# Attention kernel: the order of the engines' steps ahead of the second pair of heads, and where the image norms are computed

**Profile.** One profiled execution on the slowest core, in us unless ns is written; L12 is line 12 of the kernel. 1 busy time (PEld: TensorE's weight loads), 2 busy tenths in 40 slices (PEclk: granted clock), 3 DMA queues, 4 the chain that ended last, 5 costly groups with the idle time before them and its releaser, 6 DMA issues.

```text
span 142.8 us, 3200 instructions; the slowest of 8 cores (140.9 to 142.8 us)
## 1 busy us (share of the span) xinstructions
PE 134.6 (94%) x1262; PEld 102.9 (72%) x1262; DVE 91.8 (64%) x172; ACT 89.9 (63%) x189; POOL 72.7 (51%) x108
## 2 busy tenths in 40 slices
PE   7899999985999989999999999999999999999992
PEld 7799743553577667787787778877877887888760
DVE  0007898899457859885866867777777734072652
ACT  4056488965494967867858849849849765730250
POOL 8088297697589455453550740830921720847110
PEclk9999999999599999999999999999999999999997
DMA  4899711066700000000000000000000000000000
GB/s 104 194 266 268 253 37 25 8 169 170 211 5 2 5 0 0 5 0 0 5 0 0 0 5 0 0 5 0 0 5 0 0 7 0 0 0 5 0 2 23
DMA packets 6237, 6.35 MB, mean 44 GB/s; under 512 B 1587, under 2 KB 5630, under 8 KB 6222
## 3 DMA queue, kind: packets, MB, share of 16 engines
q1 hardware_dynamic: 5934, 5.86, 15.1%
q10 hardware_dynamic: 288, 0.28, 0.6%
HBM read 4.69 MB, written 0.08 MB: 33 GB/s over the span
## 4 chain that ended last, share of the span: by engine, by line
PE 68%; DVE 11%; DMA 8%; SPq 7%; ACT 3%; issue 2%; DVEq 0%
PE val_ps L1087 19%; PE val_ps L1088 18%; PE val_ps L1090 16%; DMA c_rows<-in_ctx 8%; PE val_ps L1113 4%; PE sc_ps L1067 3%; SPq L397 3%; DVE aug L689 3%; PE max_ps L1029 3%; DVE mx L764 3%; SPq L408 2%; DVE p_hi L330 2%; DVE p_lo L333 2%; SPq L424 1%; PE val_ps L1038 1%
## 5 line engine op out<-in xcount | busy, mean ns | idle before, releaser
L1087 PE MATMUL val_ps<-aug,p_hi 128*128 128x269 f16 (+1 forms) x234 | 64.6, 279 | 0.1
L1088 PE MATMUL val_ps<-aug,p_hi 128*128 128x269 f16 (+1 forms) x234 | 64.3, 278 | 0.0
L1090 PE MATMUL val_ps<-aug,p_lo 128*128 128x269 f16 x216 | 60.0, 278 | 0.0
L621 ACT ACTIVATE p_hi<-sc_ps 128x1024 f16<-128x1024 f32 (+1 forms) x40 | 34.8, 870 | 17.8 <-PE sc_ps L1067 17.8
L764 DVE TENSOR_REDUCE mx<-max_ps 128x2 f32<-128x1024 f32 (+1 forms) x26 | 30.0, 1154 | 15.3 <-PE max_ps L1029 10.3
L625 ACT ACTIVATE p<-sc_ps 128x1024 f32<-128x1024 f32 (+1 forms) x40 | 34.8, 870 | 0.0
L489 POOL CAST aug<-v_rows 128x104 f16<-128x104 f32 (+1 forms) x21 | 9.3, 443 | 46.3 <-PE val_ps L1088 44.1
L333 POOL TENSOR_TENSOR p_lo<-p,p_hi 128x1024 f16<-128x1024 f32 x13 | 29.7, 2284 | 4.1 <-ACT p L625 4.1
L1087 PEld LDWEIGHTS val_ps<-aug,p_hi 128*128 128x128 f16 (+1 forms) x234 | 22.8, 97 | 5.8 <-DVE p_lo L333 0.3
L1088 PEld LDWEIGHTS val_ps<-aug,p_hi 128*128 128x128 f16 (+1 forms) x234 | 22.9, 98 | 3.5
L1090 PEld LDWEIGHTS val_ps<-aug,p_lo 128*128 128x128 f16 x216 | 21.1, 98 | 3.8
(11 more groups left out here) (149 smaller groups left out, 155.7 us busy)
## 6 DMA issues: line engine op xcount, KB each, us to landing
c_rows<-in_ctx SPq DMA_DIRECT2D x3, 512.0 KB, 8.6
cT_raw<-in_ctxT SPq DMA_DIRECT2D x5, 256.0 KB, 5.9
k_stack<-k_hi SPq DMA_DIRECT2D x8, 103.8 KB, 2.4
image_sb<-in_image SPq DMA_DIRECT2D x1, 536.5 KB, 4.7
k_stack<-k_lo SPq DMA_DIRECT2D x4, 103.8 KB, 2.4
cT_raw<-in_ctxT SPq DMA_DIRECT2D x2, 128.0 KB, 3.9
first_sb<-in_first ACTq DMA_DIRECT2D x1, 197.5 KB, 3.3
query_sb<-in_query SPq DMA_DIRECT2D x1, 180.0 KB, 5.1
```

Source lines behind the costliest of these rows:

```text
L621: nc.scalar.activation(p_hi[0:n, m % 2, :, s0:s0 + k, :].rearrange("p a s q -> p a (s q)"), src, ACT.Exp, bias=P_SHIFT, scale=S_SCALE).the ...
L1087: nc.tensor.matmul(acc, hi, x_hi, start=(s == 0), stop=False)
L1088: last = nc.tensor.matmul(acc, hi, x_lo, start=False, stop=(s == NT - 1))
L1090: nc.tensor.matmul(acc, p_lo[:, par, a, s, :], x_hi, start=False, stop=False)
```

**Starting point.**

- time, median of 3 runs: 145.19 us (144.73 to 145.25)
- the profiled execution: time, span of its slowest core: 144.6 us, 142.8 us
- spans of the 8 cores, core 0 first: 142.6, 141.4, 141.1, 141.3, 141.2, 140.9, 141.1, 142.8 us
- mean granted TensorE clock, core 0 first: 0.981, 0.995, 0.994, 1.000, 1.000, 1.000, 1.000, 0.983
- busy in the slowest core (share of the span): PE 134.6 us (94%), DVE 91.8 (64%), ACT 89.9 (63%), POOL 72.7 (51%)

**Task.**

```python
q, k_t, v_t = heads(x @ W_q), heads(text @ W_k), heads(text @ W_v)      # 20 heads of 8; 1597 text tokens of 256
probs_t = softmax(q @ k_t.T * 8**-0.5)
text_out = probs_t @ v_t
attn_scores = q @ heads(image @ W_k_ip).T * 8**-0.5                     # the last 4 tokens are image tokens
qsem = l2norm(probs_t @ text)                                           # 20 heads x 128 queries x 256
fused = attn_scores + 0.5 * qsem @ l2norm(image).T
probs_ip = softmax(fused) * spatial_mask
out = (text_out + probs_ip @ heads(image @ W_v_ip)) @ W_out + b_out + x
```

**Modification.** All four lists are dealt anew. In ScalarE's, `rows 3` comes ahead of `k1 0`, `rows 2` and `rows 0`, and `read 0` (which reads pair 0's first head out of PSUM) behind `e 1 2`. In VectorE's, `rows 0` and `rows 3` come ahead of `k1 1`, and `floor` (a maximum with a tiny number) is gone; GpSimd does it later, in `image_norm`, which now runs after pair 2's steps. `lo 1 2` moves from VectorE to GpSimd and `lo 1 1` from GpSimd to VectorE. TensorE's `norms` product stands second and its pieces have another order. SyncE issues the copies of `k_part[0]` to the first stacked quad ahead of the wait for VectorE's `k1`.

```diff
--- before.py
+++ after.py
@@ -188,7 +188,7 @@
         k_const, v_hi = sem("k_const"), sem("v_hi")
         q_zero = sem("q_zero")
         const_rows = sem("const_rows")
-        squared = sem("squared")
+        squared, image_norms = sem("squared"), sem("image_norms")
         warm = sem("warm")
         quad_in = [sem(f"quad_in{quad}") for quad in range(QUADS)]
 
@@ -215,24 +215,24 @@
         def stages_of(text):
             return [tuple(int(w) if w.isdigit() else w for w in stage.split()) for stage in text.split(",")]
 
-        PE_ORDER = stages_of("""v 0, v 1, t 0, q 0, v 2, q 1, t 1, v 3, norms, first 0, t 2, v 4, v 5, t 3, v 6, t 4, first 1, half 0, t 5, k1 0,
-            first 2, t 6, k1 3, first 3, half 1, first 4, turn 0, k1 1, s 0, half 2, k1 2, s 1,
-            hh 0 0, s 2, hh 1 0, hh 0 1, hl 0 1, hh 1 1, s 3, hl 1 1, turn 1, hh 1 2, hl 0 0, hh 0 2, next 0, hl 0 2, hh 0 3, lh 0 1,
-            hl 1 0, hl 0 3, next 1, hl 1 2, lh 0 2, hh 1 3, lh 0 0, next 2, hl 1 3, lh 1 0, lh 1 1, lh 1 2, next 3""")
-        ACT_ORDER = stages_of("""hi 0, v 0, weights, hi 1, out_k 0, v 1, hi 2, q 0, q 1, v 2, hi 3, out_k 2, v 3, hi 4, hi 5, v 5, hi 6, rows 1,
-            out_k 5, v 6, v 4, out_k 6, k1 0, rows 2, k1 3, rows 0, rows 3, k1 1, e 0 0, k1 2, e 0 1, e 0 2, e 0 3, e 1 0, e 1 1, read 0,
-            e 1 2, e 1 3, read 1""")
-        DVE_ORDER = stages_of("""lo_k 0, lo_k 1, lo_k 2, q 0, out_k 1, q 1, norms, lo_k 3, first 1 0, first 0 0, lo_k 4, out_k 3, lo_k 5, out_k 4,
-            first 0 1, lo_k 6, first 1 1, first 0 2, first 0 3, parts 0, first 1 3, turned 0, k1 0, k1 3, rows 3, first 1 2, k1 1, k1 2,
-            floor, rows 0, parts 1, rows 2, turned 1, lo 0 3, m 2 0, m 2 1, m 2 2, m 2 3, parts 2""")
-        POOL_ORDER = stages_of("""identity, squares, const 1, const 2, const 3, const 4, scale 1, image, values 0, values 1, rows 1, lo 0 0, lo 0 1,
-            lo 0 2, lo 1 0, values 2, lo 1 1, power, values 3""")
+        PE_ORDER = stages_of("""v 0, norms, v 1, t 0, q 0, v 2, t 1, q 1, v 3, first 0, t 2, v 4, t 3, v 5, first 1, t 4, v 6, k1 3, t 5, half 0, t 6,
+            first 2, k1 0, first 3, half 1, first 4, turn 0, k1 1, s 0, half 2, k1 2, hh 0 0, s 1, hl 0 0, hh 1 0, s 2, hh 0 1,
+            hl 1 0, s 3, hh 1 1, hl 0 1, hh 1 2, turn 1, hh 0 2, hl 0 2, next 0, lh 0 0, hl 1 2, hl 1 1, next 1, hh 0 3, hh 1 3,
+            hl 1 3, hl 0 3, lh 0 1, lh 0 2, next 2, lh 1 0, lh 1 2, lh 1 1, next 3""")
+        ACT_ORDER = stages_of("""hi 0, v 0, weights, hi 1, v 1, out_k 0, hi 2, q 0, q 1, v 2, hi 3, out_k 2, v 3, out_k 3, hi 4, hi 5, v 4, v 5, hi 6,
+            out_k 5, v 6, rows 1, out_k 6, k1 3, rows 3, k1 0, rows 2, rows 0, k1 1, e 0 0, k1 2, e 0 1, e 0 2, e 0 3, e 1 0,
+            e 1 1, e 1 2, read 0, e 1 3, read 1""")
+        DVE_ORDER = stages_of("""norms, lo_k 0, lo_k 1, out_k 1, lo_k 2, q 0, q 1, lo_k 3, first 1 0, first 0 0, lo_k 4, lo_k 5, out_k 4, first 0 1,
+            lo_k 6, first 1 1, first 0 2, first 0 3, parts 0, k1 0, turned 0, first 1 3, first 1 2, k1 3, rows 0, rows 3, k1 1,
+            k1 2, parts 1, rows 2, turned 1, lo 0 3, m 2 0, m 2 1, m 2 2, lo 1 1, m 2 3, parts 2""")
+        POOL_ORDER = stages_of("""squares, identity, const 1, const 2, const 3, const 4, scale 1, image, values 0, values 1, rows 1, lo 0 0, lo 0 1,
+            lo 0 2, lo 1 0, values 2, lo 1 2, values 3""")
 
         def tally(order):
             return {name: i + 1 for i, name in enumerate(order)}
 
 
-        UNCOUNTED = ("m", "turn", "parts", "s", "next", "hh", "hl", "lh", "lo", "e", "read", "weights", "identity", "squares", "power",
+        UNCOUNTED = ("m", "turn", "parts", "s", "next", "hh", "hl", "lh", "lo", "e", "read", "weights", "identity", "squares",
                      "const", "half", "image", "values")
         PE_AT, ACT_AT, DVE_AT, POOL_AT = (
             tally([stage for stage in order if stage[0] not in UNCOUNTED])
@@ -240,7 +240,7 @@
 
 
         BANK_TURNS = [stages_of("v 0, q 0, v 4, k1 3"), stages_of("v 1, v 3, v 6, k1 1"),
-                      stages_of("v 2, norms, v 5, k1 0, k1 2")]
+                      stages_of("norms, v 2, v 5, k1 0, k1 2")]
         BANKS = {stage: bank for bank, turns in zip((val_ps[0], val_ps[1], max_ps[:, 1, :]), BANK_TURNS) for stage in turns}
         BANK_BEFORE = {stage: before for turns in BANK_TURNS for before, stage in zip(turns, turns[1:])}
         BANK_BEFORE["v", 4] = ("q", 1)
@@ -312,7 +312,7 @@
 
         def lo_on_pool(m, u):
 
-            return u in {0: (0, 1, 2), 1: (0, 1)}.get(m, (1,))
+            return u in {0: (0, 1, 2), 1: (0, 2)}.get(m, (1,))
 
         def lo_count(m, u):
 
@@ -375,7 +375,7 @@
                              (third, 2, "parts", n), (turn, 0, "turn", n), (turn, 1, "rows", n)])
 
             if m == 1:
-                work.extend([(4, 0, "turn", 2), (4, 1, "rows", 2), (4, 2, "lo", 1, 2), (6, 4, "lo", 1, 3)])
+                work.extend([(4, 0, "turn", 2), (4, 1, "rows", 2), (6, 4, "lo", 1, 3)])
                 score(2, (7, 11, 15, 19), (14, 0, 25, None))
                 maximum(3, (7, 11, 15, 19), 25)
             elif m + 1 < PAIRS:
@@ -436,11 +436,13 @@
                     stack_rows(q_stack, quad, r, part)
 
             sp.wait_ge(pro_act, max(ACT_AT["k1", c] for c in range(NCH)))
-            sp.wait_ge(pro_dve, max(DVE_AT["k1", c] for c in range(NCH)))
             for quad in range(1, QUADS):
                 sp.wait_ge(const_rows, quad)
-                for r, part in ((0, k_part[0]), (1, k_part[1]), (2, k_part[0])):
-                    stack_rows(k_stack, quad, r, part)
+                stack_rows(k_stack, quad, 0, k_part[0])
+                stack_rows(k_stack, quad, 2, k_part[0])
+                if quad == 1:
+                    sp.wait_ge(pro_dve, max(DVE_AT["k1", c] for c in range(NCH)))
+                stack_rows(k_stack, quad, 1, k_part[1])
             sp.dma_start(output_sb[:], output_in).then_inc(output_landed, 16)
             sp.dma_start(image_sb[:], image_in).then_inc(image_landed, 16)
             sp.dma_start(bout_sb[:], bout).then_inc(bout_landed, 16)
@@ -466,12 +468,14 @@
             pool.wait_ge(pool_init, 4)
 
             def image_norm():
-                pool.wait_ge(pro_dve, DVE_AT["floor",])
+                pool.wait_ge(pro_dve, DVE_AT["norms",])
                 pool.wait_ge(pool_init, 2)
-                nc.gpsimd.tensor_tensor(ip_rn[:], ip_n2[:], half_pow[:, 0:IP], ALU.pow).then_inc(pool_init, 1)
-                pool.wait_ge(pool_init, 5)
+                nc.gpsimd.tensor_scalar(ip_n2[:], ip_n2[:], EPS * EPS, None, ALU.max).then_inc(image_norms, 1)
+                pool.wait_ge(image_norms, 1)
+                nc.gpsimd.tensor_tensor(ip_rn[:], ip_n2[:], half_pow[:, 0:IP], ALU.pow).then_inc(image_norms, 1)
+                pool.wait_ge(image_norms, 2)
                 nc.gpsimd.tensor_scalar(sem_rn[:, 0, :], ip_rn[:], SEM_SCALE, None, ALU.mult)
-                nc.gpsimd.tensor_scalar(sem_rn[:, 1, :], ip_rn[:], -SEM_SCALE, None, ALU.mult).then_inc(pool_init, 1)
+                nc.gpsimd.tensor_scalar(sem_rn[:, 1, :], ip_rn[:], -SEM_SCALE, None, ALU.mult).then_inc(image_norms, 1)
 
             def rows_scale(h):
                 pool.wait_ge(rows_in[h], 16)
@@ -526,8 +530,6 @@
                 nc.gpsimd.tensor_tensor(ip_sq[:], ip_cols, ip_cols, ALU.mult).then_inc(squared, 1)
 
             for name in POOL_ORDER:
-                if name[0] == "power":
-                    image_norm()
                 if name[0] == "const":
                     nc.gpsimd.memset(k_stack[:, name[1], :], -1.0 / S_SCALE).then_inc(const_rows, 1)
                 if name[0] == "identity":
@@ -548,6 +550,8 @@
                 values_of(2 * m)
                 lo_part(m, 1)
                 values_of(2 * m + 1)
+                if m == 2:
+                    image_norm()
                 if m == 3:
                     whole_queries()
             post_pow(0, EARLY)
@@ -725,10 +729,6 @@
                 dve.wait_ge(pro_pe, PE_AT["norms",])
                 return nc.vector.tensor_reduce(ip_n2[:], BANKS["norms",][:, 0:NE * IP].rearrange("p (e i) -> p i e", e=NE), AX.X,
                                                ALU.add)
-
-            def floor():
-                dve.wait_ge(pro_dve, DVE_AT["norms",])
-                return nc.vector.tensor_scalar(ip_n2[:], ip_n2[:], EPS * EPS, None, ALU.max)
 
             def ip_blocks():
 
@@ -873,7 +873,7 @@
                 dve.wait_ge(post_pe, PE_POST["text", k])
                 post_step(stage, "textT", nc.vector.tensor_copy(textT[:, k, :], sc_ps[k][0:CG, 0, 0:S]))
 
-            stages = {"q": q, "lo_k": lo_k, "out_k": out_k, "k1": k1, "norms": norms, "floor": floor, "rows": rows, "first": first,
+            stages = {"q": q, "lo_k": lo_k, "out_k": out_k, "k1": k1, "norms": norms, "rows": rows, "first": first,
                       "turned": turned}
             for name in DVE_ORDER:
                 if name in DVE_AT:
@@ -889,7 +889,7 @@
```

(2 more changed lines are left out.)

**After the run.** Run time went up by 0.81%.

| | before | changed |
|---|---|---|
| median of 10 executions each | 144.94 us (144.63 to 145.85) | 146.27 us (145.28 to 147.8) |
| ratio to before, 95% interval | | 1.0081 (1.0044 to 1.0117) |
| profiled execution | 144.6 us, span 142.8 | 145.48 us, span 143.7 |
| spans of the cores, core 0 first | 142.6, 141.4, 141.1, 141.3, 141.2, 140.9, 141.1, 142.8 | 143.6, 143.4, 141.0, 143.2, 140.8, 141.5, 141.1, 143.7 |
| cores with a mean granted clock under 0.99 | 2 (cores 0 and 7) | 4 (0, 1, 3 and 7) |

The changed kernel is slower by 0.8%, and it is so through some cores only: those that keep their clock end at 140.8 to 141.5 us, as before (140.9 to 141.4), but the others end at 143.2 to 143.7 us, and there are four of them where there were two. Over all ten executions of the changed kernel 40 of 80 cores have a mean clock under 0.99.

The account below looks back on a forecast made before the run. The stretch before about 42 us was taken to be bound by handovers, with VectorE and GpSimd holding each other up; 1.4 us back less 0.4 lost gave 145.2 - 1.0 = 144.2 us, range 143.0 to 146.0.

Parts of the forecast that it names:

- TensorE's wait for q_max: Before about 42 us: with the maximum off VectorE, TensorE's wait for q_max vanishes, 1.4 us back.
- The late rows: ScalarE's early rows 3, landing at 23.37 us, moves the first exponential from 24.18 to about 26.6 us.
- The clock dip: Clock dip to 0.76 in 36 to 42 us: it may go or move; nothing counted.
- Pair 1 opens at 40.9 us: End of the early stretch, read 0 behind e 1 2: pair 1 opens at about 40.9 us, not 41.9; 1.0 gained.
- The way to the other side: TensorE, starved from 23 to 27.6 us, can't catch up; with the wait for read 0, 146.2 us; slower had 0.25.
- step 3: Ahead of pair 1: ScalarE's 2.76 us idle time swallows the 2.4 us delay almost whole; TensorE loses about 0.4 us.

**Why the prediction was wrong.**

The kernel was forecast to be faster, 144.2 us; it took 146.27 us and was 0.8% slower.

**The main cause.** The new order puts ScalarE's `rows 3` ahead of three stages that were ready. Its data lands only at about 23.4 us, so ScalarE idles 2.6 us. With that one stage back in its place and all else as changed, the kernel took 140.87 us, 2.5% less than before the change; the early place costs 3.3%. Put early in the kernel before, alone, it costs 1.7%. On cores whose clock did not dip the rest of the new order gains 2.6 us: from pair 0's first exponential to the end they need 114.4 to 114.5 us instead of 117.0 to 117.2. The early `rows 3` uses that up, as the first exponential itself comes 2.6 us later, and dips of the clock on the other cores make the loss. It acts in two ways:

- *A delay that reaches the end whole.* With matmuls that nobody reads put into TensorE's wait, which kept its clock up, the kernel still took 143.33 us, 2.5 us more than with `rows 3` back. First exponentials, pair 1's exponentials and ends of the cores all come 2.1 us later there, as a mean of the eight cores.
- *The clock.* `k1 0` of ScalarE, `k1 0` of VectorE, `turned 0` and TensorE's first score unit `s 0` stand in one chain, so TensorE goes idle for 1.7 to 2.9 us. On four of eight cores the granted clock is 0.60 to 0.69 in 26 to 30 us; four matmuls took 3.56 us instead of 1.98, and those cores end at 143.2 to 143.7 us, the others at 140.8 to 141.5. The slowest core is the time. The unread matmuls took this away and brought the ratio from 1.008 to 0.992. In the kernel before, whose VectorE runs `turned 0` ahead of `k1 0`, an early `rows 3` did not hold up `s 0`, and only one core of eight dipped in 26 to 30 us.

**Step by step.**

1. *VectorE is held up less by GpSimd, and TensorE's wait for q_max (what VectorE's `turned` makes of queries and maxima, and the scores need) ends: 1.4 us back.* Right, and the gain was larger. TensorE's wait for q_max vanished. With `rows 3` in its old place the row step took 1.68 us (2.68 before) and the 61-partition subtraction 0.82 us (2.02 before), and from pair 0's first exponential to pair 1's it was 7.71 us instead of 9.38, 1.7 us less. The Trainium skill (SBUF — State Buffer, "SBUF: two separate sides") says that the two engines share a port pair, that an instruction of VectorE with two SBUF inputs and one of GpSimd lock it against each other, and that the lock is held for the whole instruction. The traces agree with it: the row step took 2.68 us beside GpSimd's subtractions, and 1.23 us on the slowest core of the changed kernel, where it was all but over when GpSimd's next one started.

2. *The late rows delay ScalarE's first exponential to about 26.6 us.* Right: 26.61 us.

3. *ScalarE's 2.76 us of idle time ahead of pair 1 swallow that delay, and TensorE loses 0.4 us.* **This step failed.** The idle time was no slack. Pair 1's first score unit needs q_max, q_max needs the turn on TensorE, and the turn stands behind pair 0's pieces, which need the exponentials. When the exponentials move, what ends the idle time moves as well. With `rows 3` early in the kernel before, the idle time was 2.76 us again, and pair 1's exponential came at 35.60 us instead of 33.56. In the new order the idle time is 1.1 us, with `rows 3` early (on a core that kept its clock) and with `rows 3` back: the gain on q_max shortened it, the delay did not. So TensorE lost not 0.4 us by the delay but all of it, 2.1 to 2.6 us. The 1.4 us won by VectorE and that idle time were also one and the same stretch, counted twice: once as time given back, once as room for the delay.

4. *The clock dip may go or move; nothing is counted.* **This step failed too.** The prediction itself had TensorE starved from 23 to 27.6 us, but drew only the delay from it. The dip moved ahead to 26 us, onto matmuls on which ScalarE's `k1 2` and so the next exponentials wait, and it struck four cores instead of two. Over all executions it was half the cores (40 of 80) instead of a fifth (19 of 88, the kernel before in its eleven executions under 146 us beside the experiments). It was worth about 1.6% of the time.

5. *Pair 1 opens at 40.9 us instead of 41.9, with no price for `read 0` behind `e 1 2`.* The 40.9 us is near for an undisturbed core, one whose clock did not dip (40.4 to 41.0 us), but by luck. The gain was taken against core 7 of the kernel before (41.84 us), which had a dip in it; its undisturbed cores opened at 39.9 to 40.4 us. So the stated 1.0 us was the lack of a dip and not the new order, which opened pair 1 about 0.4 us later on such cores. And the place of `read 0` costs about 1.0 us: with it ahead again undisturbed cores need 113.4 to 113.5 us from the first exponential to the end, instead of 114.4 to 114.5. With `read 0` ahead, the stretch from the first exponential to pair 1's opening is 12.9 us on such cores, where it was 16.1 before the change: 3.2 us given back where the sum had 1.4.

The way to the other side that was named, a starved TensorE that can't catch up, gave 146.2 us (145.2 + 2.4 - 1.4; nothing in it stands for the wait for `read 0`), and 146.27 came. It had right what step 3 had wrong, that the 2.4 us come through. That its number fits is in part luck, for it holds no dip: undisturbed cores ended as before the change, and the dips on the others made the loss.

Why the rows land so late: the two loads of 61 rows for which ScalarE waits were under way between 18 and 23 us, and the DMA engines' busy share was only 0.10 to 0.26 there. The Trainium skill (DMA: Bandwidth & Descriptors, "Why a DMA increments its semaphore by 16 and not by 1") says that a load is split over the largest number of engines, up to 16, that divides the slowest dimension of both its sides. By that rule 61 rows, a prime, stay on one engine. The low share agrees with it, but no kernel with another split was run, so this stays argued.

What of the remaining gain comes from which part of the change (the floor on GpSimd, `rows 0` ahead of the subtractions, `lo 1 2` on GpSimd) was not taken apart, and `rows 3` and `read 0` were not put back together.

**What to carry to other kernels.**

Idle time ahead of an instruction is slack only if what ends it does not itself depend on the work to be delayed: follow the releaser back before you spend it, and don't spend a wait twice. On an engine that works off a list in order, as ScalarE does here (2.6 us idle at `rows 3` with three stages ready behind it), a stage whose data lands late belongs behind all that is ready; compare the landing time in the trace with the place in the list. With several cores, count the cores whose clock falls: the slowest one is the time, so measure gains between cores whose clock did the same, and count from an event on the core itself when loads land at different times.

**What the runs showed of the hardware that was not expected.**

- In the changed kernel an idle stretch of TensorE of 1.7 to 2.9 us had the clock mostly at 1.2 GHz behind it (granted 0.60 to 0.69 in 26 to 30 us) on four of eight cores that ran the same program, and its length does not tell which: core 5 waited 2.9 us and kept 2.4 GHz in 26 to 30 us, core 1 waited 1.8 us and its granted clock was 0.66 there.
- Eight matmuls whose results nobody reads, in the place of the idle stretch, kept the clock up on all cores (a mean of 0.993 or more in all four executions) and made the kernel 1.6% faster.
- A dip can cost more than its own lost cycles: in the changed kernel four matmuls lost 1.6 us, but pair 1 opened 2.6 us later. Part of the rest is the wait for VectorE's maxima, 1.5 us instead of 0.5, behind a subtraction on 61 partitions that took 2.16 us instead of 0.83. Both times GpSimd subtracts beside it; where it took 0.83 us GpSimd's two took 5.15 us instead of 4.22.
- The same dip can cost nothing: in the kernel before with `rows 3` early the same four matmuls took 3.59 us on one core, and from first exponential to end it needed 117.1 us, like the cores without a dip.
